# First pair's values projected straight onto their rows; queries and keys of half one ahead of values; queries spread by pairs; the rest behind the first scores

### Which function is being tuned?

```python
qkv = (x @ w_qkv + b_qkv).reshape(b, s, 3, 16, 8)
q, k, v = (transpose(qkv[:, :, i], (0, 2, 1, 3)) for i in range(3))
scores = einsum('bhqd,bhkd->bhqk', q, k) / 128 ** 0.5
scores = where(band, scores, -inf)
x = layernorm(x + merge_heads(softmax(scores) @ v) @ w_out + b_out)
Q, K, V = split(x @ Wq.T + bq), split(ctx @ Wk.T + bk), split(ctx @ Wv.T + bv)
x = layernorm(x + merge_heads(softmax(Q @ K.T / 8 ** 0.5) @ V) @ Wo.T + bo)
p = softmax(x @ gate_w)
e = argmax(p)
x = layernorm(x + p[e] * (gelu(x @ w1[e] + b1[e]) @ w2[e] + b2[e]))
```

### What does the change do?

- The values of the first two sequences are no longer moved through `v_sb` and DMAs: 32 small matmuls (128 rows in, 32 columns of x as weights, 32 columns of values) write each head group of each key block onto its own 32 partitions, and four ScalarE copies put them into `vx`. The ones column comes from four small memsets.
- TensorE's order: queries and keys of half one, the first pair's values, the values of sequences 2 and 3, scores of units 0 and 1, then queries, keys and values of half two; cross weights' transposes in step 0 of the loop; context transposes and bias products in step 1. The 2 fillers ahead of the loop and those of steps 0 and 1 are gone, and 7 instead of 9 matmuls stand at the very start.
- ScalarE does the queries of half two and the copies of the cross weights after the exponentials of unit 0.
- The queries are spread by pairs of sequences, on VectorE and GpSimd: pairs 0 and 1 before the loop, 2 and 3 later. The keys of half two are written in step 0.
- GpSimd zeroes all of `vx`; VectorE's share of that is gone. The two bias loads that the first scores need go through ScalarE's queue.

```diff
...
         def spread_head(c, queue, half, j, s):
+            seqs = slice(CH, ROWS) if c.masked and half == 0 else halves(half)
             for i, n in c.loads_v:
-                queue.dma_start(vx[Q * j:Q * j + n, halves(half), i, j, :, :],
-                                v_sb[Q * i:Q * i + n, halves(half), j, :, :]).then_inc(s, 16)
+                queue.dma_start(vx[Q * j:Q * j + n, seqs, i, j, :, :],
+                                v_sb[Q * i:Q * i + n, seqs, j, :, :]).then_inc(s, 16)
...
             row = lambda v: v.rearrange("(a d) -> a d", a=1).broadcast_to([P, D])
-            for i, v in ((0, b_qkv[0:D]), (1, b_qkv[D:2 * D]), (4, b_qkv[2 * D:])):
-                sp.dma_start(bias_cols[:, i:i + 1], col(v)).then_inc(s_small, 16)
+            sp.dma_start(bias_cols[:, 4:5], col(b_qkv[2 * D:])).then_inc(s_small, 16)
             sp.dma_start(bias_rows[:, 0, :], row(t["L0_attn_b_out"])).then_inc(s_small, 16)
...
             spread_values(self_, 0, range(J - 1))
+            sp.wait_ge(s_vx_zero, 3)
             spread_values(self_, 1, range(J))
...
             g.tensor_copy(rel[:], rel_i[:]).then_inc(s_const, 1)
-            g.memset(vx_flat[:, 0:4096], 0.0).then_inc(s_vx_zero, 1)
+            zero_of = lambda seqs: vx[:, seqs].rearrange("p b c j w g -> p (b c j w g)")
+            g.memset(zero_of(slice(0, CH)), 0.0).then_inc(s_vx_zero, 1)
+            pool.wait_ge(s_vx_zero, 1)
+            for j in range(J):
+                g.memset(vx[Q * j:Q * j + Q, 0:CH, :, j, HD:HD + 1, :].rearrange("p b c w g -> p (b c) (w g)"), 1.0).then_inc(s_vx_ones, 1)
+            pool.wait_ge(s_vx_ones, J)
+            pool.wait_ge(s_same_row, 1)
+            g.tensor_copy(twice_bf[:].rearrange("p (h y) -> p h y", h=2), same_row[:].unsqueeze(1).broadcast_to([P, 2, Q])).then_inc(s_twice_bf, 1)
+            g.memset(zero_of(slice(CH, ROWS)), 0.0).then_inc(s_vx_zero, 1)
+
+            def queries(k):
+                pool.wait_ge(self_.s_qn, k // 2 + 1)
+                g.tensor_scalar(qx[:, of_pair(k), :, J - 1, :].rearrange("p b a y -> p (b a) y"),
+                                qn[:, of_pair(k), :].rearrange("p b (a y) -> p (b a) y", y=Q),
+                                head_mask[:, J - 1:J], 1.0, ALU.mult, ALU.mult).then_inc(self_.s_qx_pool, 1)
+
+            pool.wait_ge(s_head_mask, 1)
+            queries(0)
+            queries(1)
+            g.memset(zero_of(slice(ROWS, B)), 0.0).then_inc(s_vx_zero, 1)
+            pool.wait_ge(s_vx_zero, 2)
+            pool.wait_ge(self_.s_v_sb, 1)
+            spread_head(self_, g, 0, J - 1, s_vx_last)
             g.memset(ones_bf[:], 1.0).then_inc(s_sort_half, 1)
             g.memset(wide[:], 1.0).then_inc(s_wide, 1)
+            queries(2)
+            queries(3)
             g.memset(neg_half[:], -0.5).then_inc(s_neg_half, 1)
...
-            pool.wait_ge(s_head_mask, 1)
-            queries(0)
-            pool.wait_ge(s_vx_zero, 2)
-            pool.wait_ge(self_.s_v_sb, 1)
-            spread_head(self_, g, 0, J - 1, s_vx_last)
-            queries(1)
             pool.wait_ge(s_pt, 2)
...
-            def project_values(c, half, to_bank):
-                by_rows = c.w[2].rearrange("p (g j d) -> p j d g", g=G, j=J) if c.masked else c.w[2]
-                for i in range(ROWS):
-                    last = mm(bank(to_bank)[0:c.n_keys, i * D:(i + 1) * D], c.kv_t[:, ROWS * half + i, 0:c.n_keys], by_rows,
+            self_rows = w_qkv[:, 2 * D:].rearrange("p (g j d) -> p j d g", g=G, j=J)
+
+            def project_values(c, first, number, to_bank):
+                by_rows = self_rows if c.masked else c.w[2]
+                for i in range(number):
+                    last = mm(bank(to_bank)[0:c.n_keys, i * D:(i + 1) * D], c.kv_t[:, first + i, 0:c.n_keys], by_rows,
                               start=True, stop=True)
...
+
+            def project_first_values(to_bank):
+                for b in range(CH):
+                    for i in range(NQ):
+                        at = (b * NQ + i) * HD * G
+                        for j in range(J):
+                            last = mm(bank(to_bank)[Q * j:Q * j + Q, at:at + HD * G], xt[:, b, Q * i:Q * i + Q], self_rows[:, j],
+                                      start=True, stop=True, tile_position=(0, Q * j), skip_group_check=True)
+                last.then_inc(s_vx_ps, 1)
...
                     pe.wait_ge(s_prob, m - 1)
-                if c.masked and n in (0, 2 * ROWS):
-                    pe.wait_ge(c.s_qx_dve, b // ROWS + 1)
-                    pe.wait_ge(c.s_qx_pool, b // ROWS + 1)
+                if c.masked and n % (2 * CH) == 0:
+                    pe.wait_ge(c.s_qx_dve, b // CH + 1)
+                    pe.wait_ge(c.s_qx_pool, b // CH + 1)
                     pe.wait_ge(c.s_kn, b // ROWS + 1)
...
                 pe.wait_ge(s_pt, m + 1)
-                if n == 0:
+                if m == 0:
+                    pe.wait_ge(s_vx_first, J)
+                if n == (2 * CH if c.masked else 0):
                     pe.wait_ge(c.s_vx[0], 16 * (J - 1 if c.masked else J) * len(c.loads_v))
-                if m == 0:
+                if m == 2 * CH:
                     pe.wait_ge(s_vx_last, 16 * len(c.loads_v))
...
             pe.wait_ge(s_ones, 1)
-            keep_clock(7, 9)
+            keep_clock(7, 7)
             pe.wait_ge(s_ident, 1)
...
             pe.wait_ge(s_w_qkv, 16)
-            for half in range(2):
-                pe.wait_ge(s_xt[half], 1)
-                if half == 0:
-                    project_values(self_, 0, AV)
-                project(self_.w[0], xt, half, S, 2 + 2 * half, self_.s_q_ps)
-                project(self_.w[1], xt, half, S, 3 + 2 * half, self_.s_k_ps)
-            pe.wait_ge(s_w_cross, 64)
-            for i in range(4):
-                last = tr(bank(OUT)[:, i * D:(i + 1) * D], w_cross[:, i, :], ident[:])
-            last.then_inc(s_wt_ps, 1)
+            pe.wait_ge(s_xt[0], 1)
+            project(self_.w[0], xt, 0, S, 2, self_.s_q_ps)
+            project(self_.w[1], xt, 0, S, 3, self_.s_k_ps)
+            project_first_values(AV)
+            project_values(self_, CH, ROWS - CH, OUT)
             pe.wait_ge(s_band, 1)
             pe.wait_ge(s_twice_bf, 1)
-            pe.wait_ge(s_small, 16 * 5)
+            pe.wait_ge(s_xt[1], 1)
             scores(0)
             scores(1)
-            pe.wait_ge(self_.s_v_sb, 1)
-            project_values(self_, 1, AV)
-            pe.wait_ge(s_wt_sb, 1)
-            pe.wait_ge(s_w_late, 16 * 6)
-            for c in chains:
-                value_bias(c)
-            pe.wait_ge(self_.s_qn, 2)
-            pe.wait_ge(self_.s_kn, 2)
-            pe.wait_ge(s_context, 16)
-            context_features()
-            pe.wait_ge(cross.s_out_bias, 1)
-            pe.wait_ge(s_wide, 1)
-            filler(OUT, 2)
-            pe.wait_ge(self_.s_v_sb, 2)
+            project(self_.w[0], xt, 1, S, 4, self_.s_q_ps)
+            project(self_.w[1], xt, 1, S, 5, self_.s_k_ps)
+            pe.wait_ge(s_vx_first, J)
+            project_values(self_, ROWS, ROWS, AV)
+
+            def cross_weights():
+                pe.wait_ge(s_w_cross, 64)
+                pe.wait_ge(self_.s_v_sb, 1)
+                for i in range(4):
+                    last = tr(bank(OUT)[:, i * D:(i + 1) * D], w_cross[:, i, :], ident[:])
+                last.then_inc(s_wt_ps, 1)
...
                     scores(m + 2)
+                if m == 0:
+                    cross_weights()
+                    pe.wait_ge(self_.s_v_sb, 2)
+                if m == 1:
+                    pe.wait_ge(self_.s_qn, 2)
+                    pe.wait_ge(self_.s_kn, 2)
+                    pe.wait_ge(s_context, 16)
+                    pe.wait_ge(s_w_late, 16 * 6)
+                    context_features()
+                    pe.wait_ge(s_wt_sb, 1)
+                    pe.wait_ge(s_small, 16 * 3)
+                    for c in chains:
+                        value_bias(c)
                 if m == 2:
...
                     project_out(n)
-                if m < 4:
+                if m in (2, 3):
+                    if m == 2:
+                        pe.wait_ge(cross.s_out_bias, 1)
+                        pe.wait_ge(s_wide, 1)
                     filler(OUT, 1)
...
             act.dma_start(w_qkv[:], t["L0_attn_w_qkv"]).then_inc(s_w_qkv, 16)
+            for i in range(2):
+                act.dma_start(bias_cols[:, i:i + 1], t["L0_attn_b_qkv"][i * D:(i + 1) * D].rearrange("(p a) -> p a", a=1)).then_inc(s_qk_bias, 16)
...
+
+            def first_values(from_bank):
+                act.wait_ge(s_vx_ps, 1)
+                act.wait_ge(s_vx_ones, J)
+                by_block = bank(from_bank)[:, 0:CH * NQ * HD * G].rearrange("p (n m) -> p n m", m=HD * G)
+                for j in range(J):
+                    rows = slice(Q * j, Q * j + Q)
+                    copy(vx[rows, 0:CH, :, j, 0:HD, :].rearrange("p b c d g -> p (b c) (d g)"), by_block[rows]).then_inc(s_vx_first, 1)
...
```

(70 more changed lines are left out.)

### What does the profiler show before the change?

One profiled execution on the slowest core, in us unless ns is written; L12 is line 12 of the kernel. 1 busy time (PEld: TensorE's weight loads), 2 busy tenths in 40 slices (PEclk: granted clock), 3 DMA queues, 4 the chain that ended last, 5 costly groups with the idle time before them and its releaser, 6 DMA issues.

```text
span 159.7 us, 5506 instructions
## 1 busy us (share of the span) xinstructions
PE 139.1 (87%) x2071; PEld 116.2 (73%) x2071; DVE 120.0 (75%) x343; ACT 98.5 (62%) x386; POOL 66.0 (41%) x116
## 2 busy tenths in 40 slices
PE   7997999999999999989899994796759999999600
PEld 7956786989989888877789774462228999999500
DVE  4996689577968969899898986545824888999620
ACT  3243977769868888898998884111306776776200
POOL 8999050001106116061230101276310288888880
PEclk9999999999999999999999999779599999999975
DMA  5853222294111620117966000493013232000100
GB/s 121 182 94 80 48 53 54 42 250 135 26 40 33 178 84 19 28 42 291 385 263 252 12 2 0 112 357 143 18 52 77 57 86 51 28 21 22 30 0 0
DMA packets 20435, 15.04 MB, mean 94 GB/s; under 512 B 9055, under 2 KB 17768, under 8 KB 20411
## 3 DMA queue, kind: packets, MB, share of 16 engines
q1 hardware_dynamic: 19403, 13.32, 28.7%
q0 software_dynamic: 864, 1.19, 2.5%
q10 hardware_dynamic: 144, 0.20, 0.7%
HBM read 7.24 MB, written 6.24 MB: 84 GB/s over the span
## 4 chain that ended last, share of the span: by engine, by line
PE 49%; POOL 16%; DVE 14%; ACT 8%; issue 7%; DMA 3%; SPq 0%; POOLq 0%; DVEq 0%
PE ps L577 16%; POOL out L501 9%; PE ps L555 8%; POOL rstd L506 6%; DVE pt L956 5%; ACT prob_x L824 4%; PE ps L524 4%; PE ps L643 3%; DVE qx L929 2%; PE ps L550 2%; PE ps L592 2%; PE ps L609 2%; PE ps L598 2%; DMA slots<-x_rows,slot_of 1%; PE ps L620 1%
## 5 line engine op out<-in xcount | busy, mean ns | idle before, releaser
L577 PE MATMUL ps<-pt,vx 128*64 128x128 f32 (+2 forms) x448 | 34.7, 294 | 3.2 <-DVE pt L956 2.9
L577 PEld LDWEIGHTS ps<-pt,vx 128*64 128x64 f32 x448 | 29.4, 211 | 9.0 <-DVE pt L956 5.2
L824 ACT ACTIVATE prob<-ps,mx 128x64 f32<-128x64 f32 (+1 forms) x128 | 29.6, 374 | 3.1 <-DVE mx L945 3.1
L453 POOL TENSOR_TENSOR rstd<-var_eps,neg_half 128x2 f32<-128x2 f32 x8 | 5.7, 707 | 58.2 <-DVE var_eps L979 58.2
L824 ACT ACTIVATE prob_x<-ps,mx 128x77 f32<-128x77 f32 x128 | 29.3, 392 | 0.0
L787 ACT ACTIVATE av_all<-ps 128x256 f32<-128x256 f32 (+1 forms) x31 | 10.3, 333 | 25.2 <-PE ps L577 14.2
L901 ACT ACTIVATE pt<-ps,b_cur 128x128 f32<-128x128 f32 x60 | 17.1, 370 | 3.9 <-PE ps L751 3.9
L501 POOL DMA_INDIRECT out<-qx x15 | 16.1, 1070 | 3.0 <-issue 3.0
L751 PE MATMUL ps<-av_all,w_cur 128*128 128x128 f32 x120 | 16.4, 280 | 0.0
L956 DVE STREAM_TRANSPOSE pt<-prob_x 128x768 f32<-128x768 f32 x16 | 15.6, 973 | 0.4 <-ACT prob_x L824 0.2
L764 PE MATMUL ps<-w_all,pt 128*128 x120 | 15.7, 275 | 0.0
(11 more groups left out here) (158 smaller groups left out, 244.0 us busy)
## 6 DMA issues: line engine op xcount, KB each, us to landing
slots<-pad SPq DMA_DIRECT2D x8, 520.0 KB, 4.7
w_all<-in_L_ffn_w SPq DMA_DIRECT2D x4, 512.0 KB, 3.8
vx<-in_L_ffn_w SPq DMA_DIRECT2D x1, 2048.0 KB, 10.2
vx<-v_sb SPq DMA_DIRECT2D x44, 32.0 KB, 1.9
qx<-slots SPq DMA_DIRECT2D x15, 65.0 KB, 1.8
x<-in_x SPq DMA_DIRECT2D x2, 256.0 KB, 4.1
b_all<-in_L_ffn_b SPq DMA_DIRECT2D x1, 512.0 KB, 4.8
slots<-pad SPq DMA_DIRECT2D x1, 455.0 KB, 3.7
```

Of the source, the lines that this page charges most:

```text
L577: last = mm(o, vx[:, b, i, :, :, 2 * u + h].rearrange("p j w -> p (j w)"), blocks_of[:, h, first:first + step * (number - 1) + 1:step, :], ...
L824: last = nc.scalar.activation(o, bank(pair(m) + i)[:, at:at + size], ACT.Exp, bias=mx[:, m % 2, i, a:a + 1])
```

### How fast was the old version?

| what | us |
|---|---|
| time, median of 3 | 164.76 (162.29 to 165.46) |
| time of the profiled execution | 161.75 |
| its span | 159.7 |
| PE busy | 139.1 (87%) |
| DVE busy | 120.0 (75%) |
| ACT busy | 98.5 (62%) |
| POOL busy | 66.0 (41%) |
| first matmul of the first scores starts at | 13.59 |
| passes of one unit's scores (32, third unit) | 0.73, behind its band passes |
| DVE memset of half of `vx`, from 4.13 | 3.47 |
| PE transposes of the four cross weights | 0.60 |
| ACT copies of them, from 12.80 | 0.78 |
| ACT copy of four sequences' values, from 17.22 | 0.65 |
| ACT queries of half two, from 11.50 | 0.69 |

### What did the forecast say?

TensorE's order and one ScalarE queue were taken to set the first attention's pace; earlier first scores against work moved behind them gave net about +1.8 us on 164.76, forecast as 166.4 us, range 163.2 to 169.0.

### Did it help?

New time over old: 1.0564, so slower.

| | before | after |
|---|---|---|
| time, median of 4 runs each | 164.38 us (162.29 to 165.46) | 171.96 us (171.85 to 173.63) |
| ratio | | 1.0564, 95% interval 1.0419 to 1.0708 |
| span of the profiled execution | 159.7 us | 170.1 us |
| mean granted TensorE clock | 0.959 | 0.913 |

The ratio compares means and leaves out executions over 1.5% above the fastest of their kernel (of the four before, 162.29 and 164.01 us remain; the table's two medians alone would give 1.046), and all medians further down leave them out too.

A forecast was written before the change was run, and what follows sets the result against it.

The forecast's parts named there:

- VectorE, without its memset and with half the query work, is ready before that: Start of the first attention: VectorE would be ready before the first scores start, near 12.3 us.
- the old 2.10 us of query spreading: Ahead of the fifth exponentials: the earlier kernel's 2.10 us of query spreading was already left out of the sum.
- the fifth block of exponentials: First attention, ScalarE: after 1.9 us of scores and maxima, the fifth would start near 28.1 us against 26.32.
- the second exponentials: First attention, ScalarE: behind moved TensorE work and 0.8 us of cross-weight copies, start about 19.8 us against 17.70.
- its +1.8 us: Whole kernel: earlier first scores and work moved behind them would net about +1.8 us on 164.76.
- The 64 passes of 32 columns: Before the first scores on TensorE: the first pair's 32 small products, estimated 0.04 us per pass, 2.6 us in all.
- the third: First attention, third exponentials: after fourth scores (0.9) and context transposes and copies (1.7), near 24.3 us against 20.52.
- a shift of the fifth block reaches the end nearly whole: Later stages: nothing changes there, so a shift at the fifth exponentials should reach the kernel's end nearly whole.
- The rival case, faster by hidden work: First attention: 64 passes overlap (1.4 us), ScalarE's copies hide in waits, 162.5 us; faster by over 2% given 0.10.
- the expected gain: Start of the first attention: first scores near 12.3 us, 1.3 us earlier than 13.59.

### Why was the prediction wrong?

**The outcome.** 166.4 us was predicted (163.2 to 169.0); it was 171.96 us, ratio 1.0564. The main cause is one instruction whose neighbour on VectorE the prediction did not look at: GpSimd's memset of the second half of the value rows (3.52 us), which after the change runs beside VectorE's spread of the first pair's queries. That spread then takes 4.41 us instead of 0.87; TensorE idles for 3.37 us, its clock goes from 2.4 towards 1.2 GHz, and everything behind is slower. With one wait that holds the memset until the first spreads are done, and nothing else changed, the kernel took 165.65 us (ratio 1.0117), with the first scores at 10.26 instead of 13.79 us. In a variant with the engines' order put back, the same wait took the time from 171.67 to 164.82 us, measured side by side.

**The step that failed** is the one that took VectorE off the path: "VectorE, without its memset and with half the query work, is ready before that", that is before TensorE reaches the first scores, put at 12.3 us. VectorE began the spreads at 9.02 us but finished them at 13.43. The change took a memset off VectorE and gave it to GpSimd, and the prediction counted that as time won; it did not ask what VectorE would be running when GpSimd came to it. The trace of before already had a hint: of its six single spreads, each twice as wide, four took 0.47 to 0.49 us, one 1.31 us beside GpSimd's addition of the residual and one 1.09 us beside GpSimd's own spread.

The Trainium skill's page "SBUF — State Buffer", section "Who interferes with whom", has this as a rule: VectorE and GpSimd share one pair of ports, and whichever of them issues first holds it for a whole instruction while the other is fully blocked; VectorE's copies and its multiplications by a scalar can take part, in a fast mode, and its reductions on this chip cannot. The traces agree on the whole instruction and on the reductions. A spread was held for 3.89 us and ended 0.15 us behind the memset's end (12.91 and 12.76), while two maxima that read PSUM beside the same memset took 0.56 and 0.41 us, as elsewhere. Who issued first, and in which mode the spread ran, they do not show: the held spread is listed from 9.02 us, when GpSimd's own spreads were still running, and the memset, listed from 9.24, went ahead of it.

**A second step failed in the same way.** The prediction took "the old 2.10 us of query spreading" ahead of the fifth block of exponentials out of its sum and put nothing in its place. But the change puts the third pair's spreads there, half as wide, and they took 2.97 us, 2.45 us of it a single one that ended 0.15 us behind GpSimd's addition of the residual (32.13 and 31.98). With the memset held back they still took 2.96 us: the scores of the fifth unit were ready at 25.12 us and their maxima began at 26.46. Spreads of the usual 0.87 us would have let them begin with the scores: by an estimate from these rows the collision keeps the fifth block back by about 1.2 us. Holding the addition back was not tried.

**The clock** was left out of the sum: every pass was priced at full speed. With nine matmuls whose results nobody reads in TensorE's two waits, and VectorE blocked as long as ever, the granted clock stayed 1.00 and four passes took 1.98 instead of 2.85 us. The medians are 167.91 and 171.96 us: about 4 us of the loss is the lower clock. The first fall stands behind the idle 3.37 us that come from the held spread. The second stands behind a wait of 1.51 us for the second exponentials, and such a fall (0.50 from 22 to 26 us) remained with the memset held back; with the order of before put back as well, the clock was 1.00 up to 100 us. The page "TensorE: Matmul & The Clock Gate" of the Trainium skill, section "HAM oscillation — how this bites in real kernels", says that a wait can throttle the matmuls behind it; this trace agrees, with 0.57 of full speed behind the idle 3.37 us. In the same trace it is at 0.53 from 24 to 30 us, behind the wait of 1.51 us. With the nine added matmuls, though, it stayed 1.00 behind a wait of 2.03 us, so the length of the wait does not decide it alone.

**The order**, which the prediction made the whole of its +1.8 us (164.76 and 1.8 make 166.6; it forecast 166.4), is a small term in the runs. It is true that the second exponentials wait on ScalarE behind values, queries and the copies of the cross weights. But with the order of before put back and the memset left where it was, the kernel took 171.67 us (ratio 1.0458). With the memset held back, the ratio was 1.0117 (1.0019 to 1.0215) with the new order and 1.0019 (0.9977 to 1.0062) with the old one: a difference of about 1%, and the intervals overlap.

**Mis-sized terms, and luck.** The 64 passes of 32 columns were put at 2.6 us and took 1.11, or 0.017 us each; this helped. With the memset held back the first scores start at 10.26 us, 2.0 us earlier than predicted, the second exponentials at 17.52 instead of 19.8 and the third at 21.67 instead of 24.3. From the third to the fifth block, however, 5.67 us pass instead of 3.8, because of the third pair's spreads and a clock at 0.50. So that the fifth starts there at 27.34 us, near the predicted 28.1, is two errors of opposite sign, and not a sign that the sum was right. In the real kernel it starts at 33.70 us, 5.6 us off. That a shift of the fifth block reaches the end nearly whole held: 1.0 us at the fifth block and 0.9 us at the end with the memset held back, 7.4 us at the fifth block and 8.5 us behind both attentions in the real kernel. The rival case, faster by hidden work, had the nearer price for the passes (1.4 us) and, with VectorE free, its early start; but the kernel then took 165.65 us, not its 162.5.

**Where the expected gain went.** With the memset held back and the order of before, the first scores start at 12.95 us, 0.64 us ahead of before, the second exponentials at 18.02 us, 0.32 us behind, and the fifth at 27.10 us, 0.78 us behind. Between the first two stand the second pair's spreads, 1.80 us long, in VectorE's list ahead of the second maxima; before the fifth stand the third pair's, 2.55 us long beside GpSimd's addition, where before there were 2.10 us. That these are the only places where the 0.64 us went was not tried.

### What carries over to other kernels?

Moving a memset or a copy from VectorE to GpSimd is not free even if GpSimd has time: look which VectorE instructions it will run beside, and keep those between SBUF operands that the critical chain waits for apart from it, by order or by one wait. When a change leaves TensorE without work ahead of a dependent stage, price what stands behind at the lower clock too. Check for such a collision before blaming the order: one added wait tells them apart. And when work is moved into a later step, enter it in that step's sum: half the width does not mean half the time.

### What did the runs show of the hardware that was not expected?

- One 3.52 us GpSimd memset held a VectorE instruction, which takes 0.33 us elsewhere, for its whole length (3.89 us), though the memset's row names no input and the two work on different tiles. It ended 0.15 us behind the memset. The same holds beside GpSimd's addition of the residual: 2.45 us, 0.15 us behind the addition's end.
- GpSimd work in small instructions does it too: with the order of before put back and the memset not held, one spread of the same width took 3.15 us, beside the end of GpSimd's own spreads and a row of short memsets and index fills of 0.1 to 1.4 us each.
- VectorE reductions from PSUM were not slowed by the same memset (0.56 and 0.41 us).
- Sixty-four passes with 32 columns of weights and 32 of data over four column tiles took 1.11 us, and reading their 32-partition results with four ScalarE copies took 1.57 us, more than the matmuls.
- With the memset held back, TensorE waited 1.51 us (17.91 to 19.41); the granted clock was still 1.00 up to 21 us and then 0.50 from 22 to 26 us, with TensorE busy. With nine unused matmuls added in TensorE's waits, one of 2.03 us was followed by 1.00.
